# The state products of a Mamba-style layer, formed in two column tiles of 64 stationary columns each

## The edit

Each of the four 128 x 128 products of a call is split by its output rows. The first matmul takes the stationary columns 0 to 63 of bT and writes PSUM partitions 0 to 63, the second takes columns 64 to 127 and writes partitions 64 to 127. Both contract over all 128 states and both stream all 128 columns of cT. What arrives in the bank, the waits ahead of the call and the semaphore after its last matmul are as before.

```diff
                     for b in range(BH):
-                        last = nc.tensor.matmul(ps_t[:, b, :], bT[:, half * BH + b, :], cT[:, half * BH + b, :],
-                                                start=True, stop=True)
+                        for part in range(2):
+                            rows = slice(part * P // 2, (part + 1) * P // 2)
+                            last = nc.tensor.matmul(ps_t[rows, b, :], bT[:, half * BH + b, rows], cT[:, half * BH + b, :],
+                                                    start=True, stop=True)
                     last.then_inc(s_cb, 1)
```

## The computation

```python
# per batch b and group g, after projection, causal convolution and silu:
# Bm, Cm: [128 tokens, 128 states]     hidden: [128 tokens, 16 heads, 64]
cb[s, t]   = sum_n Bm[s, n] * Cm[t, n]                  # the state products
mix[s, t]  = exp(sum of decay over s < . <= t) * cb[s, t]  # for s <= t, per head
y[t, head] = sum_s mix[s, t] * (hidden[s, head] * dt[s, head]) + skip[head] * hidden[t, head]
```

## Where the time went without the edit

| | |
|---|---|
| median of 3 runs | 3736.73 us (3733.08 to 3740.26) |
| span of the profiled execution | 3732.6 us |
| TensorE (PE) busy over the span | 3428.5 us, 92% |
| TensorE weight loads (PEld) | 2874.6 us, 77% |
| VectorE (DVE) busy | 2610.9 us, 70% |
| ScalarE (ACT) busy | 1894.1 us, 51% |
| GpSimd (POOL) busy | 1099.6 us, 29% |
| mean granted TensorE clock | 0.973 |

### One profiled run, no edit

The page is one execution under the profiler, slowest core; times in us unless marked ns, Lnnn a source line. Parts: engine busy times, 40 slices in busy tenths (PEclk is TensorE's granted clock), DMA queues, the critical chain, the costliest instruction groups (busy, mean ns, idle before and its releaser), DMA issues. The chain is left out here.

```text
span 3732.6 us, 56473 instructions
## 1 busy us (share of the span) xinstructions
PE 3428.5 (92%) x18892; PEld 2874.6 (77%) x18892; DVE 2610.9 (70%) x3870; ACT 1894.1 (51%) x4108; POOL 1099.6 (29%) x869
## 2 busy tenths in 40 slices
PE   5999999999999999999979999998489889999995
PEld 3787878878788787887868888887367678888884
DVE  6877777777777777777776777776766466666665
ACT  4565656655566565665544444443156444444441
POOL 3432243322433224332243323331211022222221
PEclk9999999999999999999999999999699889999998
DMA  2001100010000100001011100100100010010001
GB/s 66 17 29 46 29 26 22 29 47 29 26 22 29 47 29 30 18 29 47 23 50 43 46 29 30 40 29 1 53 1 0 2 58 29 31 45 29 29 12 43
DMA packets 96448, 115.61 MB, mean 31 GB/s; under 512 B 7590, under 2 KB 53179, under 8 KB 96139
## 3 DMA queue, kind: packets, MB, share of 16 engines
q1 hardware_dynamic: 96138, 111.71, 9.8%
HBM read 109.59 MB, written 2.10 MB: 30 GB/s over the span
## 5 line engine op out<-in xcount | busy, mean ns | idle before, releaser
L1508 POOL TENSOR_TENSOR mb_seg_hi<-mb_through,mb_decay_hi 128x1024 fp32r<-128x1024 f32 x128 | 269.6, 2106 | 912.3 <-PE mb_ps_s L1598 912.2
L1859 DVE SCALAR_TENSOR_TENSOR mb_conv<-mb_padded,mb_conv_w,mb_conv 128x512 f32<-128x512 f32 x480 | 372.0, 776 | 159.4 <-ACT mb_conv L1717 132.6
L1499 POOL TENSOR_TENSOR mb_hid<-mb_hid,mb_skip_now 128x512 f32<-128x512 f32 x128 | 251.6, 1965 | 239.6 <-DVE mb_hdt L1877 239.6
L1610 PEld LDWEIGHTS mb_ps_w<-mb_hdt,mb_mix 128*128 128x128 f32 x2048 | 242.0, 191 | 70.9 <-DVE mb_mix L1891 60.0
L1610 PE MATMUL mb_ps_w<-mb_hdt,mb_mix 128*128 128x64 f32 x2048 | 249.8, 275 | 38.0 <-DVE mb_mix L1891 37.0
L208 PE MATMUL mb_ps_x<-mb_h_hi,mb_wx_hi 128*128 128x512 f32 x640 | 267.3, 418 | 17.1 <-DVE mb_wx_lo L1847 17.1
L1891 DVE TENSOR_TENSOR mb_mix<-mb_mix,mb_cb 128x1024 f32<-128x1024 f32 x128 | 252.7, 1974 | 10.6 <-ACT mb_mix L1746 10.6
L755 ACT ACTIVATE xa_probs<-xa_masked,xa_negmax 128x128 f32<-128x128 f32 x512 | 199.5, 391 | 115.6 <-DVE xa_negmax L876 115.6
L210 PE MATMUL mb_ps_x<-mb_h_hi,mb_wx_lo 128*128 128x512 f32 x640 | 256.2, 400 | 0.0
L209 PE MATMUL mb_ps_x<-mb_h_lo,mb_wx_hi 128*128 128x512 f32 x640 | 254.2, 397 | 0.0
L748 ACT ACTIVATE xa_o_hi<-xa_ps_o 128x512 fp32r<-128x512 f32 x128 | 76.5, 598 | 329.7 <-PE xa_ps_o L210 329.7
(11 more groups left out here) (360 smaller groups left out, 9766.5 us busy)
## 6 DMA issues: line engine op xcount, KB each, us to landing
mb_raw_x<-L_attn_in_proj_w SPq DMA_DIRECT2D x80, 256.0 KB, 2.9
mb_raw_g<-L_attn_in_proj_w SPq DMA_DIRECT2D x64, 256.0 KB, 2.8
mb_raw_o<-L_attn_out_proj_w SPq DMA_DIRECT2D x64, 256.0 KB, 3.1
xa_raw_a<-L_xattn_wq SPq DMA_DIRECT2D x8, 1024.0 KB
xa_raw_a<-L_xattn_wo SPq DMA_DIRECT2D x8, 1024.0 KB, 5.2
xa_raw_a<-L_xattn_Wq SPq DMA_DIRECT2D x8, 1024.0 KB
xa_raw_a<-L_xattn_Wo SPq DMA_DIRECT2D x8, 1024.0 KB, 5.4
X<-x SPq DMA_DIRECT2D x8, 256.0 KB, 4.6
```

Source lines behind the costliest of these rows:

```text
L1499: nc.gpsimd.tensor_tensor(rows, rows, over(skip_now[:], 2, PH), ALU.mult).then_inc(s_skip, 1)
L1508: nc.gpsimd.tensor_tensor(seg_hi[:], over(through[:], 1, HB), over(decay_hi[:, b, heads].bitcast(F32), 2, P), ALU.mult).then_inc(s_seg, 1)
L1610: last = nc.tensor.matmul(ps_w[b % 2][:, cols], mix[b % 2][:, j, :], hdt[:, cols], start=True, stop=True)
L1859: nc.vector.scalar_tensor_tensor(out=conv[:, part, :], in0=padded[:, part, j:j + P], scalar=taps[j], in1=conv[:, part, :], op0=ALU.mult, o ...
```

## Forecast, written ahead of the run

The prediction took TensorE to set the pace, busy 1785.31 of 1879 us in the layer. It summed 3736.7 + 14 - 2 = 3749 us without overlap, 3737 to 3742 us with it, and leaned to 3748 us; range 3735 to 3757 us.

## Timing with the edit

About level: a run takes 0.3% more time than it did.

The changed kernel takes 3750.66 us (median of 9 runs, 3745.24 to 3752.26) against 3739.00 us for the kernel before (9 runs, 3732.05 to 3748.12; the 3736.73 us above is the median of the first three of them). The ratio is 1.003, with a 95% interval from 1.0022 to 1.0038: slower by 8 to 14 us. The profiled execution has a span of 3750.3 us at a mean granted clock of 0.969, where that of before has 3732.6 us at 0.973.

The account below looks back on a forecast made before the run.

Parts of the forecast that it names:

- The prediction's likeliest case: At the 16 calls: array halves work one after the other, 0.89 us more a call, 14.2 us in all; 3749 us.
- The rival of the prediction: At the calls: halves overlap, a call stays near 0.89 us; 3737 to 3742 us; held a little less likely, no chance given.
- an estimate of 164 ns for each change of shape: Entering and leaving the split array: a possible drain of 275 - 111 = 164 ns, twice a call, 5.2 us in all.
- nearly all of the added time reaches the end: In the changed layer: TensorE sets the pace, no idle time before the state products, so added time mostly reaches the end.
- 1 to 3 us hidden in waits for VectorE: Before the heads: part of the added time may vanish in TensorE's 37.0 us of waits for VectorE; 1 to 3 us off.
- the sum: Whole kernel: 3736.7 + 14 - 2 = 3749 us without overlap, 3737 to 3742 us with it.
- a chance of 0.57 for slower: Whole kernel: chances were faster 0.03, within 0.2% 0.40, slower 0.57.
- The base: Whole kernel before the change: 3736.7 us, the time to which the predicted terms were added.

## Afterwards

### Why the prediction came out near the time, and by a wrong step

**What costs the time.** Splitting each state product into two matmuls of 64 stationary columns made the kernel slower by 11.7 us of 3739, ratio 1.003 (1.0022 to 1.0038). About 4.9 us of that is the change of TensorE's array into the split shape and back, 16 times: 0.28 us at the first call of a group and 0.33 us at the second. The matmuls themselves cost nothing more. The remaining 5 to 7 us come with the delay and not with the tiles: with full products and 0.33 us of needless work put into each call instead, the kernel took 3751.69 us, 11.5 us over the kernel before. By the clock records, 3 to 5.6 us of them are more time at TensorE's lower clock; that is an estimate, and the rest stays open.

**The prediction's likeliest case was that the two halves of the array work one after the other, for 0.89 us more a call and 14.2 us in all.** This step failed. The halves overlap: the 16 instructions of a call start in eight pairs, 7 ns apart in a pair and 109 ns from pair to pair, and the call goes from 0.89 to 1.02 us, where one half after the other would take 1.78. With the loops over products and halves exchanged, so that neighbours in program order use the same half, the first four instructions started 109 ns apart and one by one, and the call took 1.51 us. A 64-column matmul is therefore no cheaper than a full one; it is free only beside a partner in the other half. Nothing in the trace before could show this, as it has no split instruction; the prediction gave the two cases nearly equal weight, and the wrong one was put in front.

**The rival of the prediction was full overlap, with an estimate of 164 ns for each change of shape and 5.2 us in all.** This was the right mechanism at the calls, and its size came near: 4.9 us were measured, 0.14 to 0.17 us a change. The estimate was a matmul's duration less its step; the trace shows about 93 ns more to the next start, with the weight load no longer ahead of its matmul, and some 50 ns more in the step after. For the whole kernel this case gave 3737 to 3742 us, and the time is above that. With only two of the four products split, but apart from each other, there were half as many split instructions and twice as many changes, and the loss at the calls was 0.68 us each, 10.9 us in all: it goes with the changes. The prediction had quoted the Trainium skill, "TensorEngine Tiling (Array Packing)", section "Key Properties", by which different tiles run in parallel and a change of the tiling mode drains the engine. The measured pairs and the 202 ns at either edge agree with both halves of that.

**The prediction said that nearly all of the added time reaches the end, less 1 to 3 us hidden in waits for VectorE.** Nearly all of it did, but the part that was hidden lay elsewhere. TensorE's waits for VectorE before the heads, the products of mix with the hidden values, were 36.3 and 37.2 us in two profiles of the changed kernel, after 37.0 before. In the first group 0.87 us of lag, the two calls' 0.61 us among it, vanished in a wait for ScalarE, and one stretch at the lower clock cost nothing, as most of its 1.5 us went into waits before the heads. In later groups without a fall of the clock, the traces drift apart by 0.7 to 0.8 us where the calls account for 0.61; the rest, up to 0.2 us, appears as a longer wait for the first weight tile of the next group.

**What the sum left out is what the delay does to the clock.** The case of overlap summed to 3742 us, and the time was 3750.66. The granted clock falls to 0.50 (1.2 GHz) for 3.4 us at some places of the layer and stays at 1.00 (2.4 GHz) at others with the same idle times. The places are of two kinds. One is the turn between two groups, where TensorE idles for 0.8 to 1.5 us and then, after transposes, for 2.0 to 2.8 us, waiting for VectorE's split of the next weights. The other is 2.2 to 2.5 us after the heads of a batch have waited 0.8 us for VectorE. In two profiles of the kernel before the clock fell at 2 places between 130 and 1930 us, both behind a turn; in two of the changed kernel at 6 and at 5, three and two of them of the second kind. Where it fell in the changed kernel alone, lined up against the kernel before, three places cost 1.5 us each and one cost nothing.

Over all runs that record a clock, the kernel before has a mean of 3739.9 us at 0.9714 (42 runs) and the changed one 3749.6 us at 0.9699 (16 runs). Twice the missing share of the clock times the span gives 214 and 225 us at the lower level. Half of the difference, 5.6 us, is the most that it can cost; at the 0.27 us for each us that the 42 executions show among themselves it is 3 us. With the 4.9 us of the changes of shape that makes 8 to 10.6 us, and the means differ by 9.7 us. The Trainium skill, "TensorE: Matmul & The Clock Gate", section "Part 1: The HAM clock gate (the "warmup" mystery)", says that the gate runs free of the kernel. That a place costs time in one kernel and none in the other with the same idle times, agrees. That five of six places came back within 0.5 us in a second execution of the changed kernel is no sign of it, but two executions are too few to tell.

**So the predicted 3748 us, and a chance of 0.57 for slower, came near by two errors that cancel:** 14.2 us, less 2, for a serial array that is not serial, in place of 4.9 us for its edges and 5 to 7 us that the sum did not have. The base was off as well: 3736.7 us was the median of three runs, where nine gave 3739.0.

**What stays open.** How surely a small delay brings more time at the lower clock is not settled. One full product more in each call, 0.22 us, cost 4.0 us (0 to 6.7), hardly more than its own 3.6, although its one profile had five such stretches; 0.33 us cost 11.5 us (8 to 19). The two intervals do not meet. That the loss above the calls comes with the delay is shown by the run without tiles; that it goes through the clock is borne out by the records of the clock, up to some 2 us, and no run took the clock's part away. A kernel whose turn between groups no longer idles would test only one of the two kinds of places; neither was tried. Why the clock falls at one place and not at its like in another group is not known from these traces.

### What to carry to other kernels

Splitting a full 128-column float32 product into two column tiles gained nothing here although the tiles overlap, because a pair takes the step of the full matmul (109 ns against 112), and each change of the array's shape cost about 0.15 us: if tiles are used, put them all in one block and let neighbours in program order use different halves. When a TensorE-bound kernel has recurring idle places, here of 0.8 to 2.8 us, a small delay may cost more than itself (5.3 us of it cost 11.5), in part through the granted clock; compare low-clock stretches between the traces before looking for a wait. And a total that comes out as forecast does not prove its terms: count the steps between the starts.

### What the runs showed of the hardware

- Two float32 matmul instructions on different halves of the columns start 7 ns apart and each is recorded with 272 ns (323 ns in a call's first pair), against 275 ns for a full one. The trace does not name the halves, but in program order the two passes of one product stand side by side, and with the loops exchanged such neighbours started 109 ns apart. So TensorE seems to have started a pass of the other half ahead of the second pass of the first, and within such a call the order of the starts is not the program's.
- A change between the full and the split array costs 0.14 to 0.17 us on this chip, in either direction: 202 instead of 109 ns to the next start, and some 50 ns more in the step after it. The weight load that otherwise starts 0.11 us ahead of its matmul starts with it there.
- Of the stretches at 1.2 GHz in the layer, both of the kernel before and five of the six of the changed one came back within 0.6 us in a second execution. The profiles of the kernels with a delay have 4 to 8 of them, those of the kernel before 2.
- A us more at 1.2 GHz went with 0.27 us more of time among 42 executions of the kernel before, not with half a us; so part of it seems to fall where TensorE does not set the pace, as the stretch of the changed kernel that cost nothing did.
